# Graph network kernel: leaky sums kept in PSUM, exponential columns taken earlier, block addresses loaded sixteen at a time

## What was changed

In the GAT passes the leaky maximum is written back to PSUM in place, the multiplication by `att` reads it there and writes it to SBUF, and TensorE waits for that multiplication before it overwrites the bank. ScalarE takes the exponential columns of a group ahead of the copy of the next group's first pair sum (in all attention passes; in the non-GAT passes that copy doesn't exist). VectorE loads the 16 block addresses of a slot in one go ahead of the weighing, where it loaded 8 there and 8 ahead of the rescaling (in all attention passes). `sum_places(nc, e, tile, n)`, called in both versions, loads n values of the table into VectorE registers and lowers an address for each.

```diff
--- before.py
+++ after.py
@@ -988,10 +988,8 @@
                 e.back_ready.wait(act, a_no, s + 1)
                 nc.scalar.activation(exvH[:, :, :, hs], exE, ACT.Copy).then_inc(e.excol_ready.sem, 1)
 
-            def slot(s, w, qw, cur=True, chain=True, weigh=True, ahead=True):
+            def slot(s, w, qw, cur=True, chain=True, ahead=True):
                 u, q = two(w, qw)
-                if weigh:
-                    exp_columns(s - 2)
                 if chain:
                     keep_scores(s - 1)
                 if cur:
@@ -1003,16 +1001,17 @@
                     exps(s - 1)
                 if cur:
                     keep_pair_sums(s, 3)
-                    if ahead:
-                        keep_pair_sums(s + 1, 0)
+                if chain:
+                    exp_columns(s - 1)
+                if cur and ahead:
+                    keep_pair_sums(s + 1, 0)
 
             keep_pair_sums(0, 0)
             for s in range(ways):
-                slot(s, s, 0, chain=s > 0, weigh=s > 1)
+                slot(s, s, 0, chain=s > 0)
             turns(slot, ways, NG - 1, ways)
             slot(NG - 1, (NG - 1) % ways, (NG - 1) // ways, ahead=False)
             slot(NG, NG % ways, NG // ways, cur=False)
-            slot(NG + 1, (NG + 1) % ways, (NG + 1) // ways, cur=False, chain=False)
 
         @block.vector
         def _(dve):
@@ -1020,7 +1019,7 @@
                 c, k = J * s + j, j % 2
                 if gat:
                     e.zc_ready.wait(dve, gat_no, c + 1)
-                    V.scalar_tensor_tensor(e.prod[:, k, :], ps[:, BZ + k, :], 0.2, e.prod[:, k, :], ALU.mult, ALU.max)\
+                    V.scalar_tensor_tensor(ps[:, BZ + k, :], ps[:, BZ + k, :], 0.2, e.prod[:, k, :], ALU.mult, ALU.max)\
                         .then_inc(e.prod_ready.sem, 1)
                     return
                 v, qv = buffer(w, qw)
@@ -1034,8 +1033,8 @@
             def weight_att(s, j):
                 if gat:
                     e.prod_ready.wait(dve, a_no, J * s + j + 1)
-                    pr = e.prod[:, j % 2, :].rearrange("p (g d) -> p g d", d=D)
-                    V.tensor_tensor(pr, pr, att.unsqueeze(1).to_broadcast([P, GC, D]), ALU.mult).then_inc(e.att_step.sem, 1)
+                    pr, summed = (t.rearrange("p (g d) -> p g d", d=D) for t in (e.prod[:, j % 2, :], ps[:, BZ + j % 2, :]))
+                    V.tensor_tensor(pr, summed, att.unsqueeze(1).to_broadcast([P, GC, D]), ALU.mult).then_inc(e.att_step.sem, 1)
 
             def score(s, j):
                 if gat:
@@ -1121,8 +1120,8 @@
                 at = 256 * (t % 2)
                 V.tensor_tensor(a, a, ps[:, BP + (t // 2) % 4, at:at + PW], ALU.add).then_inc(e.acc_step.sem, 1)
 
-            def blocks_of(s, first):
-                return sum_places(nc, e, GT * s + first, 8)
+            def blocks_of(s, first, n):
+                return sum_places(nc, e, GT * s + first, n)
 
             def slot(s, w, qw, cur=True, chain=True, weighs=True, late=True, index_on=True):
 
@@ -1136,8 +1135,13 @@
                     if late:
                         for k in range(n, m):
                             add(o, 8 + k, bb[k])
-                if late:
-                    bb = blocks_of(o, 8)
+                if late and weighs:
+                    both = blocks_of(o, 8, 16)
+                    bb, bp = both[0:8], both[8:16]
+                elif late:
+                    bb = blocks_of(o, 8, 8)
+                elif weighs:
+                    bp = blocks_of(p, 0, 8)
                 if late:
                     e.p_ready.wait(dve, a_no, UNITS * (o + 1))
                 if weighs:
@@ -1153,7 +1157,6 @@
                     turn_ends(r)
                 late_adds(5, 8)
                 if weighs:
-                    bp = blocks_of(p, 0)
                     rescale(p, w % 2, bp[0])
                 if chain:
                     chain_forward(r, v)
@@ -1223,7 +1226,10 @@
                     here[v][j].wait(pe, here_no, 64 * (qv + 1))
                 if not (static(s, 1) and j < 2):
 
-                    e.prod_ready.wait(pe, a_no, c - 1)
+                    if gat:
+                        e.att_step.wait(pe, gat_no, c - 1)
+                    else:
+                        e.prod_ready.wait(pe, a_no, c - 1)
                 if gat:
 
                     nc.tensor.matmul(ps[:, BZ + k, :], e.ident[:, :], home(v, j).rearrange("p g d -> p (g d)"), start=True, stop=False)
```

## What the kernel has to compute

```python
def gatv2(x, src, dst, Wl, bl, Wr, br, att, bias, heads, out_ch):
    xl = (x @ Wl + bl).reshape(n, heads, out_ch)
    xr = (x @ Wr + br).reshape(n, heads, out_ch)
    e = leaky_relu(xl[src] + xr[dst], 0.2)
    score = einsum('ehc,hc->eh', e, att)
    smax = segment_max(score, dst, num_segments=n)
    ex = exp(score - smax[dst])
    denom = segment_sum(ex, dst, num_segments=n)
    alpha = ex / (denom[dst] + 1e-16)
    out = segment_sum(xl[src] * alpha[:, :, None], dst, num_segments=n)
    return out.reshape(n, heads * out_ch) + bias
```

## The kernel as it stood

| | |
|---|---|
| time, median of 3 runs | 9610.13 us (9596.09 to 9622.86) |
| the profiled execution's own time | 9615.6 us |
| its span | 9613.9 us |
| TensorE busy / VectorE busy | 4784.7 us (50%) / 5057.7 us (53%) |
| GpSimd busy / ScalarE busy | 4904.1 us (51%) / 1099.3 us (11%) |
| mean granted TensorE clock | 0.721 of full speed |
| GAT products (L1023), first and last start | 3128.9 and 6092.4 us, 416 of them |

### Profiler output for the unedited kernel

How to read it: one execution, slowest core, us unless ns; L and a number is a source line. 1 busy time by engine, 2 the same in 40 slices (tenths; PEclk the granted TensorE clock), 3 DMA queues, 4 the chain that set the end, 5 groups by cost and what they waited for, 6 DMA issues and landing times. The chain is left out here.

```text
span 9613.9 us, 88647 instructions
## 1 busy us (share of the span) xinstructions
PE 4784.7 (50%) x25719; PEld 4062.6 (42%) x25719; DVE 5057.7 (53%) x13699; ACT 1099.3 (11%) x3162; POOL 4904.1 (51%) x5168
## 2 busy tenths in 40 slices
PE   2333334445552466666366655754444466444445
PEld 2222323444442344444244444644444465444444
DVE  3222224555557466666466666545555554555556
ACT  2222221000000111111011111110000011000001
POOL 3555554555551565564455655135555513555551
PEclk7666666776666677777677777877776787767677
DMA  3333333444442333333233333444444445444443
GB/s 110 111 127 112 126 117 101 161 163 161 161 160 69 97 120 118 115 121 106 78 110 118 119 118 118 118 165 158 159 160 160 160 115 167 160 160 160 159 160 83
DMA packets 396998, 1264.72 MB, mean 132 GB/s; under 512 B 121980, under 2 KB 175798, under 8 KB 310134
## 3 DMA queue, kind: packets, MB, share of 16 engines
q1 hardware_dynamic: 191152, 762.76, 21.6%
q0 software_dynamic: 201328, 493.18, 18.4%
q10 hardware_dynamic: 4054, 3.24, 0.1%
HBM read 1085.24 MB, written 173.47 MB: 131 GB/s over the span
## 5 line engine op out<-in xcount | busy, mean ns | idle before, releaser
L739 POOL DMA_INDIRECT gathered_rows<-table_l,gather_index x4176 | 4061.9, 973 | 3466.4 <-DVE weighted_rows L1112 1352.2
L1265 PE MATMUL ps<-weighted_rows,onehot 128*128 128x136 f32 (+2 forms) x8320 | 1637.5, 361 | 2099.5 <-DVE acc L1122 1686.9
L1265 PEld LDWEIGHTS ps<-weighted_rows,onehot 128*128 128x128 f32 x8320 | 1442.9, 258 | 2264.2 <-DVE acc L1122 1264.6
L1232 PEld LDWEIGHTS ps<-dst_side,onehot_t 128*128 128x128 f32 x8320 | 1450.1, 255 | 391.9 <-issue 356.2
L1232 PE MATMUL ps<-dst_side,onehot_t 128*128 x8320 | 1506.2, 341 | 92.6 <-issue 66.2
L1122 DVE TENSOR_TENSOR acc<-acc,ps 128x136 f32 (+2 forms) x4160 | 1183.8, 285 | 109.0 <-PE ps L1265 7.5
L1031 DVE TENSOR_TENSOR products<-gathered_rows,ps 128x512 f32<-128x512 f32 x420 | 284.7, 678 | 1059.6 <-remote 974.8
L739 POOL DMA_INDIRECT weights<-table_l,gather_index x612 | 581.6, 950 | 485.4 <-DVE weighted_rows L1112 313.7
L858 PE MATMUL ps<-gathered_rows,onehot 128*128 128x128 f32 x1664 | 323.2, 359 | 926.5 <-ACT gathered_rows L797 614.9
L1023 DVE SCALAR_TENSOR_TENSOR products<-ps,products 128x512 f32<-128x512 f32 x416 | 281.3, 676 | 947.9 <-ACT products L970 627.4
L821 DVE TENSOR_TENSOR acc<-acc,ps 128x128 f32 x832 | 238.4, 287 | 1005.3 <-remote 821.9
(11 more groups left out here) (294 smaller groups left out, 4990.8 us busy)
## 6 DMA issues: line engine op xcount, KB each, us to landing
onehot_t<-onehots_turned SPq DMA_DIRECT2D x260, 1024.0 KB
onehot<-onehots SPq DMA_DIRECT2D x260, 1024.0 KB
gathered_rows<-table_l,gather_index POOLq DMA_INDIRECT x4176
onehots<-onehot SPq DMA_DIRECT2D x52, 1024.0 KB
onehots_turned<-onehot_t SPq DMA_DIRECT2D x52, 1024.0 KB
table_l<-gathered_rows SPq DMA_DIRECT2D x50, 1024.0 KB, 4.4
segment_flags_sb<-segment_flags SPq DMA_DIRECT2D x1300, 8.2 KB
onehot<-type_mask_rows SPq DMA_DIRECT2D x50, 256.0 KB, 5.2
```

The source lines that it names most:

```text
L739: pool.indirect_dma_start(out=home(v, t // GC)[:, t % GC, :], out_offset=None, in_=table, in_offset=bass.IndirectOffsetOnAxis(ap=e.idx[:, ...
L1232: ins = nc.tensor.matmul(ps[:, BZ + k, g * P:(g + 1) * P], e.ohT[:, u, t * P:(t + 1) * P], kRows[:, bass.ds(bs[t % 8], D)], start=not gat, ...
L1265: ins = nc.tensor.matmul(ps[:, BP + n % 4, 256 * g:256 * g + PW], e.oh[:, u, t, :], exvT[:, t, :], start=True, stop=True)
```

## Measured

Run time went up by 3.4%.

| | before | changed |
|---|---|---|
| time, median of 8 runs | 9609.33 us | 9928.52 us |
| profiled execution's own time / span | 9615.6 / 9613.9 us | 9923.97 / 9922.3 us |
| ratio of the times | | 1.0336 (95% interval 1.0324 to 1.0348) |
| GpSimd's first to last gather: first attention pass | 1353.6 us | 1383.2 us |
| the same: two GAT passes | 1396.0 and 1403.7 us | 1533.1 and 1525.5 us |

The kernel became 3.4% slower. The two GAT passes carry 137 + 122 = 259 us of it, the three other attention passes 30 + 11 + 11 = 52 us. The pass lengths are the distances between the first and the last gather of each pass in one trace of each kernel.

The account below looks back on a forecast made before the run. It took a closed GAT slot chain of 20.82 + 6.73 = 27.55 us as the bound. 9610 - 104 (shorter gather sweep) + 42 (address load) = 9548 us, predicted as 9550 us, range 9480 to 9640 us.

Parts of the forecast that it names:

- the stretch of 1.1 us in the sweep: GAT passes: issuing sixteen gathers takes 20.82 us instead of 19.72 us; expected mostly to vanish, 104 us less over 104 slots.
- The chain that was taken as the bound: GAT slot: sixteen gathers, fourth pair sum's copy, VectorE's last work, weighing, buffer freed; 20.82 + 6.73 = 27.55 us.
- That unexplained wait: GAT slot: fourth pair sum released only a little over 2 us after the last gather, reason not seen; VectorE idled 8.70 us.
- The load of sixteen addresses: Ahead of the weighing: gap grows by some 0.4 us, 42 us more over 104 GAT slots; nothing counted in three other passes.
- ScalarE's order: Exponential columns taken earlier: claimed to give nothing, as the weighing didn't wait for them in the GAT passes.
- The rival named: GAT passes: stretch stays, second eight addresses cost 0.79 us per slot; 82 us more, 9692 us; slower by over 0.3%: 0.20.

## Looking back

### Why the prediction was wrong

The prediction was 9550 us; the kernel took 9928.52 us, against 9609.33 us before.

- **The main cause.** A GAT slot is the work on sixteen tiles in one of the two GATv2 passes. In it GpSimd issues sixteen gathers, the sweep, while TensorE makes four pair sums in PSUM that ScalarE copies and VectorE scores. In the kernel before the sixth gather took 1.67 us instead of 0.94 us (and the eleventh 1.30 us), because VectorE's attention product, the multiplication by `att`, read two SBUF operands at that moment. With the longer sixth gather TensorE's signal of the third pair sum came through in the middle of the sweep: ScalarE's copy followed the matmuls by 1.15 us. The change removed the interruption, and the copy now follows by 13.8 us, after the sweep's end, so that VectorE has two quarters of the slot's work left then instead of one; a GAT slot grew from 27.5 to 30.6 us and the two passes by 259 us. It is shown by putting an interruption back: with everything of the change kept and GpSimd held ahead of the sixth gather (idle for 1.48 us instead of 0.30 us), the kernel took 0.9934 of the time before instead of 1.0336, and the GAT slot fell to 25.0 us, below the 27.5 us, because the fourth pair sum then came within the sweep too.
- **The step that failed: the stretch of 1.1 us in the sweep was expected to vanish and to give 104 us back.** It did vanish: the sweep fell from 20.82 to 19.72 us (the one gather of 1.67 us that was named is 0.73 us of it, the one of 1.30 us most of the rest). But a shorter link was counted as a gain with the rest of the slot left as it was. The stretch decided which quarter VectorE stalls at. With only the leaky maximum kept in PSUM and TensorE's wait moved, which should have given the 104 us by this reckoning, the kernel took 1.0436 of the time before.
- **The chain that was taken as the bound** (gathers, a wait of 2 us for the fourth pair sum, VectorE's last quarter, the weighing, the next gathers) was there, and the prediction said openly that it did not see why the fourth pair sum came only after the sweep. That unexplained wait was the warning: the fourth pair sum's matmuls are recorded to end 10.3 us ahead of ScalarE's copy (3638.43 and 3648.70 us), and the third pair sum is made within the same sweep and is exposed to the same wait. What was left out is that the wait could take in the quarter before.
- **The load of sixteen addresses** was said to add 0.4 us to the chain in the GAT passes and nothing elsewhere. The 0.4 us had no measured source; the load adds 0.84 us (a gap of 1.16 us ahead of the weighing instead of 0.32 us in the first attention pass, and 1.17 us in the GAT passes). That VectorE waits for ScalarE there in all three other passes was misread for the first of them, where the gap was 0.32 us in most slots; in the last two it was already 1.29 and 0.62 us (medians). The first attention pass grew by 30 us and the last two by 11 us each, but how much of this the load costs is not shown: among the kernels run on one chip the first attention pass took 1405.5 us with the load alone, and 1403.3 and 1378.7 us with ScalarE's order alone and the PSUM part alone, which change nothing in it. Worse, by itself it also takes the interruption away: it removes the 0.79 us gap ahead of the rescaling, the attention product runs earlier against the gathers, and the sixth gather takes 1.01 us instead of 1.67 us. Alone it made the kernel 2.7% slower.
- **ScalarE's order** was said to give nothing, and alone it measured 0.9997 (0.9987 to 1.0006): right.
- **The rival named** (the stretch stays and the load costs its whole 0.79 us, 9692 us) had the load about right and the stretch wrong. The rival that came true wasn't among those weighed.
- **Not the cause:** TensorE's wait for the attention product in place of the leaky maximum. Put alone into the kernel before, it measured 1.0007 (0.9989 to 1.0025).

What stays open is why TensorE's signals come late while gathers follow one another unbroken. TensorE's records show its matmuls done by 3734.43 us and ScalarE's copy at 3748.26 us. The signal itself is recorded at 3748.24 us, so the delay lies ahead of ScalarE. But the profile models the ends of matmuls, so it can't be said whether the writes or only the signals were late. The Trainium skill ("Perfetto Trace Analysis", section "Tensor Engine Instruction (MATMUL, LD_WEIGHTS)") says as much: the end is estimated, and the semaphore is updated once PSUM has acknowledged the bytes. No run here separates the two, and none tells a delay by GpSimd's issuing from one by the gathers' data. Nor is it shown why in the fifth group of each GAT pass the changed kernel's third pair sum came through an unbroken row, 8.2 us after the first gather.

### What to carry to other kernels

A wait whose releaser the profile calls remote, and which ends each time just after another engine's long row of work, is not to be taken as a constant: first find out which instruction ended just before it, and ask which other waits are exposed to the same thing. Before a stall on another engine is counted as a saving, ask what got through during it; that costs one short run in which only the stall is taken away, or put back by a wait. Two parts that each remove the same stall don't add, so such a change is to be tested part by part.

### What the runs showed of the hardware that was not expected

- While GpSimd issued gathers back to back (0.94 us each, 0.30 us between), the third pair sum's signal came 8.9 to 14.1 us after the recorded end of its matmuls (median 13.7 us, 72 slots of the changed kernel), 2.9 us after the end of the row's last gather in the median; with the load alone the medians were 10.5 and 0.3 us. A hold of 1.48 us ahead of the sixth gather brought the third pair sum's signal back to 0.04 us after its matmuls.
- A VectorE product of 128x512 float32 with two SBUF inputs, running as a gather begins, put that gather's end to 0.81 us after the product's end (1.67 and 1.30 us instead of 0.94 us); with one input in PSUM the sixth gather took 0.94 to 0.96 us in all 84 slots counted with only the leaky maximum moved to PSUM.
- Loading eight register addresses left VectorE idle for 0.79 us ahead of the rescaling and for 0.32 us ahead of the weighing; loading sixteen ahead of the weighing left 1.16 us, so the second eight showed with 0.84 us.
